# Graph network kernel: edge stage brought out bank by bank, its runs in four portions, one product padded to 256 columns

**Trace summary.** How to read it: one execution, slowest core, us unless ns; L and a number is a source line. 1 busy time by engine, 2 the same in 40 slices (tenths; PEclk the granted TensorE clock), 3 DMA queues, 4 the chain that set the end, 5 groups by cost and what they waited for, 6 DMA issues and landing times. The chain is left out here.

```text
span 4583.5 us, 76007 instructions
## 1 busy us (share of the span) xinstructions
PE 3669.7 (80%) x15511; PEld 2500.2 (55%) x15511; DVE 3184.0 (69%) x7621; ACT 2090.6 (46%) x5506; POOL 2529.0 (55%) x2708
## 2 busy tenths in 40 slices
PE   4787787776979995688878888888888888829995
PEld 2566566564459993455555555555555555514443
DVE  4777777776867775356666666666666676679996
ACT  1666666665734443124445545454444545520001
POOL 2777777774011113676667777777777777731110
PEclk8878778787989997777777877777777777769997
DMA  6777777775834443677777777777777777748772
GB/s 162 193 191 190 194 189 192 193 193 182 323 119 131 130 130 117 178 230 227 217 224 228 240 224 240 223 241 228 232 241 222 242 223 238 234 137 333 302 305 86
DMA packets 538298, 953.73 MB, mean 208 GB/s; under 512 B 132321, under 2 KB 336354, under 8 KB 525154
## 3 DMA queue, kind: packets, MB, share of 16 engines
q0 software_dynamic: 115040, 475.92, 32.8%
q1 hardware_dynamic: 344738, 362.52, 28.4%
q10 hardware_dynamic: 78464, 114.72, 6.9%
HBM read 772.44 MB, written 180.39 MB: 208 GB/s over the span
## 5 line engine op out<-in xcount | busy, mean ns | idle before, releaser
L687 POOL DMA_INDIRECT firsto_gs<-ta,firsto_idx x784 | 768.7, 980 | 308.7 <-issue 221.6
L1639 POOL DMA_INDIRECT msg_s<-edgeso_msg,edgeso_to x784 | 768.2, 980 | 284.6 <-issue 229.6
L1632 POOL DMA_INDIRECT edgeso_rows<-tn,edgeso_idx x784 | 754.1, 962 | 247.0 <-issue 236.2
L1709 PE MATMUL edgeso_ps<-edgeso_wt,edgeso_ft 64*128 64x128 f32 x1568 | 474.5, 391 | 355.2 <-ACT edgeso_msg L1874 336.7
L1697 PE MATMUL edgeso_ps<-edgeso_win,edgeso_pick 128*128 128x384 f32 (+2 forms) x2352 | 697.4, 458 | 57.3 <-DVE edgeso_msg L1811 57.3
L1712 PE MATMUL edgeso_ps<-edgeso_we,edgeso_fe 128*128 128x256 f32 (+1 forms) x1960 | 742.6, 491 | 0.0
L1855 ACT ACTIVATE edgeso_run<-edgeso_run,edgeso_weight 128x64 f32<-128x64 f32 x2944 | 716.7, 345 | 0.0
L1709 PEld LDWEIGHTS edgeso_ps<-edgeso_wt,edgeso_ft 64*128 64x128 f32 x1568 | 294.7, 234 | 683.8 <-issue 565.4
L1869 ACT ACTIVATE edgeso_ftr<-edgeso_ps 128x512 f32<-128x512 f32 x392 | 210.0, 579 | 983.1 <-PE edgeso_ps L1697 983.1
L1697 PEld LDWEIGHTS edgeso_ps<-edgeso_win,edgeso_pick 128*128 128x128 f32 x2352 | 496.4, 242 | 221.6 <-issue 144.9
L1776 DVE TENSOR_REDUCE edgeso_part<-edgeso_run 128x128 f32<-128x4096 f32 x49 | 383.1, 7818 | 121.7 <-issue 61.5
(11 more groups left out here) (262 smaller groups left out, 5817.3 us busy)
## 6 DMA issues: line engine op xcount, KB each, us to landing
shared<-edgeso_msg ACTq DMA_DIRECT2D x196, 260.0 KB
firsto_keyrow<-rowf SPq DMA_DIRECT2D x196, 256.0 KB
shared<-firsto_h ACTq DMA_DIRECT2D x196, 256.0 KB
second_h<-shared SPq DMA_DIRECT2D x98, 512.0 KB, 4.8
thirdo_h<-shared SPq DMA_DIRECT2D x196, 256.0 KB, 2.6
edgeso_fe<-in_fe SPq DMA_DIRECT2D x196, 256.0 KB
edgeso_win<-tn SPq DMA_DIRECT2D x196, 192.0 KB
firsto_target<-rowf SPq DMA_DIRECT2D x196, 128.0 KB
```

What stands on the lines that cost most here:

```text
L687: g.indirect_dma_start(gs[k][:, c, :], None, d.ta, bass.IndirectOffsetOnAxis(ap=idx[k][:, c:c + 1], axis=0)).then_inc(got[k], 16)
L1632: g.indirect_dma_start(rows[p][:, c, :], None, d.tn, bass.IndirectOffsetOnAxis(ap=idx[p][:, c:c + 1], axis=0)).then_inc(got[p], 16)
L1639: g.indirect_dma_start(d.msg_of[0], bass.IndirectOffsetOnAxis(ap=to[p][:, c:c + 1], axis=0), msg[0][p][:, c, :], None).then_inc(put[p], 16)
L1709: nc.tensor.matmul(ps[p % 2][:, c, 0:D], ft[p][:, c * P:(c + 1) * P], wt[:, :], start=opens(c, 0), stop=False, skip_group_check=True)
```

**Starting point.**

| | value |
|---|---|
| time, median of 3 runs | 4584.89 us (4579.14 to 4642.22) |
| profiled execution, its own time | 4585.18 us |
| span of the profiled execution | 4583.5 us |
| mean granted TensorE clock | 0.811 |
| PE busy | 3669.7 us (80%) |
| DVE busy | 3184.0 us (69%) |
| ACT busy | 2090.6 us (46%) |
| POOL busy | 2529.0 us (55%) |

**Task.**

```python
src_vec = jnp.concatenate([node_feature[node_i], stf], axis=1)      # 128 + 64
tgt_vec = jnp.concatenate([node_feature[node_j], ef, et], axis=1)   # 128 + 64 + 64
q = jax.nn.relu(src_vec @ Wq + bq).reshape(-1, 2, 64)
k = jax.nn.relu(tgt_vec @ Wk + bk).reshape(-1, 2, 64)
v = (tgt_vec @ Wv + bv).reshape(-1, 2, 64)
att = jnp.sum(q * k, axis=-1) * SCALE
m = jax.ops.segment_max(att, node_i, num_segments=N)
e = jnp.exp(att - m[node_i])
scores = e / jax.ops.segment_sum(e, node_i, num_segments=N)[node_i]
out_emb = jax.ops.segment_sum((scores[:, :, None] * v).reshape(-1, 128), node_i, num_segments=N)
```

**Change tried.** TensorE and ScalarE now hand over the three PSUM banks of a group one at a time: the join raises a semaphore for each bank, ScalarE brings out each bank with two Relu and one Copy (nine instructions in place of three), and the features of a later group wait only for the bank that they open. In three of the four chunks the product of the time features is taken with `wt` widened by 128 zero columns. ScalarE weighs a run in four portions of 8 slots, one for each group of a turn (before: three portions, in groups 1 to 3), VectorE sums each portion by itself (`run_piece`) and adds the four sums in `run_sum`; the scores of the next run now come ahead of the last portion of the previous one.

```diff
+    PIECES = R
+    SLICE = RUN // PIECES
+    BANKS = CG * 3 * D // BANK
-        wt, we = sb("wt", [DE, D]), sb("we", [P, 2 * D])
+        wt, we = sb("wt", [DE, 2 * D]), sb("we", [P, 2 * D])
...
                     if not (isinstance(i, int) and i < SUM):
-                        hold(g, part_ok, i - FETCH - 1, passed)
+                        hold(g, piece_ok, (i - FETCH - 1) * PIECES, passed)
...
+                def free(p, n, c, part, fresh):
+                    if opens(c, part) and not fresh:
+                        pe.wait_ge(tv_ok, (n - 2) * BANKS - (BANKS - 1 - bank(c, part)))
...
-                    last.then_inc(joined, 1)
+                            if (c * 3 + b) % per_bank == 0:
+                                last.then_inc(joined, 1)
...
-                        if not (first(i) and p < 2):
-                            pe.wait_ge(tv_ok, n - 2)
                         for c in range(CG):
-                            nc.tensor.matmul(ps[p % 2][:, c, 0:D], ft[p][:, c * P:(c + 1) * P], wt[:, :],
+                            free(p, n, c, 0, fresh)
+                            wide = D if opens(c, 1) else 2 * D
+                            nc.tensor.matmul(ps[p % 2][:, c, 0:wide], ft[p][:, c * P:(c + 1) * P], wt[:, 0:wide],
                                              start=opens(c, 0), stop=False, skip_group_check=True)
                             for a, b in in_banks(c, 1, 3):
+                                free(p, n, c, a, fresh)
...
+                def run_piece(q, k):
+                    nc.vector.tensor_reduce(parts[:, k, :],
+                                            run[q][:, k * SLICE:(k + 1) * SLICE, 0:D].rearrange("p s f -> p f s"), X,
+                                            ALU.add).then_inc(piece_ok, 1)
+
+                def run_sum(b, n):
+                    v.wait_ge(piece_ok, n * PIECES)
+                    step(v, nc.vector.tensor_reduce(part[:, :], parts[:, :, :].rearrange("p s f -> p f s"), X,
+                                                    ALU.add), part_ok, n)
                     v.wait_ge(old_ok, n)
-                    step(v, nc.vector.tensor_reduce(part[:, :], run[q][:, :, 0:D].rearrange("p s f -> p f s"), X,
-                                                    ALU.add), part_ok, n)
...
-                        if p == 0 and not (isinstance(i, int) and i < SUM):
-                            run_sum(i - SUM, i - SUM + 1, q)
                         if behind and p == 0:
                             run_scores(b, nb, 1 - q, pair * 16 if q else pair * 16 - 16)
+                        if p == 0 and not (isinstance(i, int) and i < SUM):
+                            v.wait_ge(weighed, (nb - 1) * PIECES)
+                            run_piece(q, PIECES - 1)
+                            run_sum(b - 1, nb - 1)
                         if behind and p == 1:
                             run_denominator(b, nb)
+                        if behind and p > 0:
+                            v.wait_ge(weighed, nb * PIECES - PIECES + p)
+                            run_piece(1 - q, p - 1)
                         if p == 2 and not (isinstance(i, int) and i < FETCH):
                             aim(i - FETCH, q)
...
+                def bring(p, n, bank):
+                    part = ps[p % 2].rearrange("p c (t f) -> p (c t) f", t=3)
+                    turned = ftr.rearrange("p c (t f) -> p (c t) f", t=2)
+                    values = msg[0][p][:, :, 0:D]
+                    relus, copies = (
+                        ((((1, 3), (0, 3)), ((0, 0), (1, 1))), (0, 0, 2)),
+                        ((((2, 4), (4, 7)), ((5, 5), (6, 6))), (1, 1, 5)),
+                        ((((7, 7), (9, 9)), ((6, 6), (10, 10))), (2, 3, 8)))[bank]
+                    for (to_a, to_b), (a, b) in relus:
+                        nc.scalar.activation(turned[:, to_a:to_b + 1:2, :], part[:, a:b + 1:3, :], ACT.Relu)
+                    c_a, c_b, a = copies
+                    nc.scalar.activation(values[:, c_a:c_b + 1, :], part[:, a:a + 3 * (c_b - c_a) + 1:3, :], ACT.Copy
+                                         ).then_inc(tv_ok, 1)
...
-                        if p == 1 and behind:
-                            run_weights(i - LATE + 1)
-                        act.wait_ge(joined, n)
...
+                        for bank in range(BANKS):
+                            act.wait_ge(joined, n * BANKS - (BANKS - 1 - bank))
+                            bring(p, n, bank)
                         if not (first(i) and p == 0):
                             store(i, (p - 1) % R, n - 1)
-                        if behind and p > 0:
-                            run_weigh(i - LATE + 1, 1 - q, range((p - 1) * RUN // 3, p * RUN // 3))
+                        if behind and p == 0:
+                            run_weights(i - LATE + 1, (i - LATE) * PIECES)
+                        if behind:
+                            run_weigh(i - LATE + 1, 1 - q, range(p * SLICE, (p + 1) * SLICE))
```

More of the change, by code:

```diff
@@ L1575, in l1_edges_ordered @@
         most, top, fall, corr, wsum, den = (sb(x, [P, HEADS]) for x in ("most", "top", "fall", "corr", "wsum", "den"))
-        part, old = sb("part", [P, D]), sb("old", [P, D])
+        parts, part, old = sb("parts", [P, PIECES, D]), sb("part", [P, D]), sb("old", [P, D])
         ps = [pb(f"ps{p}", [P, CG, 3 * D]) for p in range(2)]
@@ L1583, in l1_edges_ordered @@
         (at_f_ok, aimed, off_ok, score_ok, most_ok, top_ok, under_ok, weight_ok, wsum_ok, den_ok, state_ok, old_ok,
-         weighed, part_ok, block_ok) = (
+         weighed, weighed_tail, piece_ok, part_ok, block_ok) = (
             sem(x) for x in ("at_f_ok", "aimed", "off_ok", "score_ok", "most_ok", "top_ok", "under_ok", "weight_ok",
-                             "wsum_ok", "den_ok", "state_ok", "old_ok", "weighed", "part_ok", "block_ok"))
+                             "wsum_ok", "den_ok", "state_ok", "old_ok", "weighed", "weighed_tail", "piece_ok", "part_ok", "block_ok"))
         idx_in, f_in, t_in, got, put, stored = (
@@ L1593, in _ @@
             def _(sp):
-                sp.dma_start(wt[:, :], d.wt).then_inc(w_in, 16)
+                sp.dma_start(wt[:, 0:D], d.wt).then_inc(w_in, 16)
                 sp.dma_start(we[:, :], d.we).then_inc(w_in, 16)
-                sp.wait_ge(zero_ok, 1)
+                sp.wait_ge(zero_ok, 2)
                 for w in range(2):
@@ L1616, in body @@
                         if not first(i):
-                            hold(sp, joined, n - R, passed_sp)
+                            hold(sp, joined, (n - R) * BANKS, passed_sp)
                         base = sp.value_load(m.bases[0:1, ds(n - 1, 1)], min_val=0, max_val=N)
@@ L1670, in _ @@
                 for b in range(T - FETCH, LAST_BLOCK + 1):
-                    g.wait_ge(part_ok, b - 1)
+                    g.wait_ge(piece_ok, (b - 1) * PIECES)
                     fetch(b, b % 2)
@@ L1678, in _ @@
                 pe.wait_ge(w_in, 32)
+                pe.wait_ge(zero_ok, 1)
                 per_bank = BANK // D
@@ L1689, in in_banks, with bank @@
                     return zip([a] + cut, cut + [b])
+                def bank(c, part):
+                    return (c * 3 + part) // per_bank
+                def free(p, n, c, part, fresh):
+                    if opens(c, part) and not fresh:
+                        pe.wait_ge(tv_ok, (n - 2) * BANKS - (BANKS - 1 - bank(c, part)))
                 def join(p, n):
@@ L1704, in body @@
                         n = i * R + p + 1
+                        fresh = first(i) and p < 2
                         pe.wait_ge(f_in[p], i * 48 + 48)
-                        if not (first(i) and p < 2):
-                            pe.wait_ge(tv_ok, n - 2)
                         for c in range(CG):
-                            nc.tensor.matmul(ps[p % 2][:, c, 0:D], ft[p][:, c * P:(c + 1) * P], wt[:, :],
+                            free(p, n, c, 0, fresh)
+                            wide = D if opens(c, 1) else 2 * D
+                            nc.tensor.matmul(ps[p % 2][:, c, 0:wide], ft[p][:, c * P:(c + 1) * P], wt[:, 0:wide],
                                              start=opens(c, 0), stop=False, skip_group_check=True)
                             for a, b in in_banks(c, 1, 3):
+                                free(p, n, c, a, fresh)
                                 last = nc.tensor.matmul(ps[p % 2][:, c, a * D:b * D], fe[p][:, c * P:(c + 1) * P],
@@ L1722, in _ @@
             def _(v):
+                nc.vector.memset(wt[:, D:2 * D], 0.0).then_inc(zero_ok, 1)
                 nc.vector.memset(zero[:, :], 0.0).then_inc(zero_ok, 1)
@@ L1761, in run_denominator, with run_weigh @@
                                             ALU.add).then_inc(state_ok, 1)
-                def run_weigh(q):
+                def run_weigh(q, n):
                     for x in range(2):
                         half = slice(x * RUN // 2, (x + 1) * RUN // 2)
-                        last = nc.vector.tensor_tensor(
```

(47 more changed lines are left out.)

**Estimate beforehand.** The prediction took GpSimd's stream of indirect DMAs to bound the edge stage, not TensorE. Of at most about 113 us it expected 95 realised: 4585 - 95 = 4490 us, range 4465 to 4555.

**After the run.** Faster: a run takes 3.0% less time than it did.

| | before | after |
|---|---|---|
| median | 4590.02 us (4579.14 to 4642.22, 4 runs) | 4463.24 us (4459.4 to 4463.66, 4 runs) |
| ratio, 95% interval | | 0.970 (0.963 to 0.977) |
| profiled execution, its own time | 4585.18 us | 4462.88 us |
| span | 4583.5 us | 4461.2 us |
| mean granted TensorE clock | 0.811 | 0.860 |

A forecast was written before the change was run, and what follows sets the result against it.

The forecast's parts named there:

- GpSimd as the limit of the changed kernel: Edge stage: the loop loses some 4 of 44.4 us, falling below GpSimd's 42 us, so GpSimd takes over as limit.
- at most about 113 us can be won: Edge stage: 1617 indirect DMAs at 1.345 us take 2175 us; without waits 2062, so at most about 113 us.
- The discount on top, 95 of 113: Edge stage: of the 113 us that could be won, 95 were expected to be realised.
- the kernel before as bound by GpSimd, with VectorE's lateness as the one loss: Edge stage: GpSimd's indirect DMAs fill 285 of 300 us; the rest is almost all 17.9 us waiting for VectorE's address.
- closed loop: Edge stage: VectorE writes the address late, and waits 22.8 us for rows gathered late because GpSimd waited; the change shortens it.
- that wait of 1.7 us: TensorE waiting for ScalarE, 1.7 us a group: bringing out by banks takes most of it.
- their added small sum: VectorE's run sum in portions: an added small sum near 0.7 us, as the reduces of 512 elements.
- the long sum: VectorE's 7.8 us sum ahead of the address: only three quarters, with an added small sum, would still stand there.
- the padding at 0.95 us a group: Padded product of the time features: costs TensorE 6 x 0.16 = 0.95 us a group, less than the wait it loses.
- The forecast's way to a slower kernel: TensorE's wait stays, its clock does not gain, half the padding lands: 4678 us; slower by over 2% had chance 0.06.
- its half of 186 us: Padding, 186 us over 196 groups: half lands on the path, 4585 + 93 = 4678 us.

**Why the prediction came close, and which steps failed.**

The kernel took 4463.24 us where 4490 with a range of 4465 to 4555 had been forecast, 2 us below the range: 127 us won against the 4590.02 us measured beside it, not 95.

**The main cause of the outcome.** Before, TensorE and ScalarE passed each group to one another whole, and TensorE's matmuls stood 1.7 us a group while ScalarE brought the group out, 337 us over the stage. With its matmuls (1787 us) and 57 us of waiting for VectorE that fills TensorE's stage: this loop was the limit, and GpSimd, which issues the indirect DMAs, was idle 138 us more than now because what it needed came late. Handing over the PSUM banks one by one takes the 337 us away, and GpSimd's DMAs, 1.27 us each, become the limit. That is enough: alone it gives 4456.4 us, all of the gain. Summing the run in portions is nearly enough too: alone it gives 4482.5 us. Together they give no more, as both end at GpSimd's rate. The padding gives nothing.

**Right: GpSimd as the limit of the changed kernel.** The prediction took GpSimd's stream of DMAs, some 1.28 us each, for the floor, though TensorE had the larger busy share. In the changed kernel 235 of them fill 300 us, and the four variants that hand over by banks, different as they are, lie within 7 us of one another (4456.4 to 4463.2). The Trainium skill ("Perfetto Trace Analysis", section "Identifying the Most-Contended Engine") warns that the busy share of matmuls is a poor measure of how near TensorE is to its limit. The trace agrees: TensorE was the limit at 82% busy in the stretch before, and is not at 80% after, while GpSimd went from 72 to 76% and became the limit. That section also says that for GpSimd the busy share is a fair measure; the measurement differs, for here 76% is full, since the 0.30 us between two issues are not counted as busy.

**The failed step in size: "at most about 113 us can be won".** This ceiling was worked out from 300 us in which GpSimd waited 17.9 us for the address and 2.1 for messages. Over the whole stage the messages cost 55.0 us, so the stretch was one of the better ones: from 2100 to 2400 us only 212 DMAs were issued, not 223, with 19.9 us of waiting for messages. Over the whole stage GpSimd was idle 656.6 us, 171 more than the usual 0.30 for each of 1617 DMAs; in the changed kernel 33 of these are left, most of them at the stage's two ends. The idle time that went was 138 us, 8 came back as longer DMAs. The discount on top, 95 of 113, had no ground either: in the steady part nothing of the wait stayed.

```profile
2100.00:2400.00 300.00, 240.98 (x761) 155.33 (x761) 192.60 (x281) 136.38 (x488) 205.93 (x212) 0.74 0.72 218
```

```profile
2100.00:2400.00 300.00, 240.89 (x865) 142.16 (x865) 215.87 (x335) 175.88 (x736) 228.38 (x236) 0.87 0.80 245
```

(The same stretch before and after. After, 236 are issued here as elsewhere.)

**The failed step in cause: the kernel before as bound by GpSimd, with VectorE's lateness as the one loss.** The prediction held that GpSimd and not TensorE limits the stage, that almost all of its lost time is the wait for the address from VectorE, and that this wait belongs to a closed loop between the two (GpSimd late with gathered rows, VectorE late with the address). But with the address written three groups earlier in the kernel before, that wait vanished, the wait for messages grew from 55 to 215 us, and the kernel was 1.2% slower. And the sum in one piece costs nothing once banks are handed over (4462.7 us). TensorE's time in the edge stage shows what was missed (us; the waits are those of the matmuls' own rows, and the last group's own time comes on top of the first column):

| kernel | first to last product | matmuls busy | waits for ScalarE | waits for VectorE | granted clock |
|---|---|---|---|---|---|
| before | 2174.5 | 1786.7 | 336.7 | 57.3 | 0.77 |
| before, address earlier | 2235.2 | 1826.8 | 336.7 | 77.9 | 0.75 |
| portions alone | 2064.0 | 1721.8 | 336.8 | 14.9 | 0.80 |
| banks alone | 2044.4 | 1574.6 | 0 | 477.4 | 0.83 |
| the whole change | 2045.3 | 1640.0 | 0 | 421.1 | 0.88 |
| whole groups, padding, portions | 2508.4 | 2178.5 | 336.6 | 0.5 | 0.69 |

In the kernel before, the three parts fill the stage: TensorE is at work, or waits for ScalarE to bring out the group it has just joined, and little else. The prediction counted that wait of 1.7 us as something that a shorter loop would save, not as part of the loop that set the pace. From the timeline before, TensorE starts a group at 3020.84, 3029.34 and 3041.07 us, and each start ends a wait for ScalarE:

```profile
3020.84 0.46 PE L1709 MATMUL edgeso_ps<-edgeso_wt,edgeso_ft 64*128 64x128 f32 x2 [1.76 <-ACT edgeso_msg L1874]
...
3029.34 0.48 PE L1709 MATMUL edgeso_ps<-edgeso_wt,edgeso_ft 64*128 64x128 f32 x2 [1.67 <-ACT edgeso_msg L1874]
...
3030.38 0.75 PE L1709 MATMUL edgeso_ps<-edgeso_wt,edgeso_ft 64*128 64x128 f32 x2
...
3041.07 0.46 PE L1709 MATMUL edgeso_ps<-edgeso_wt,edgeso_ft 64*128 64x128 f32 x2 [1.76 <-ACT edgeso_msg L1874]
...
3046.24 7.82 DVE L1776 TENSOR_REDUCE edgeso_part<-edgeso_run 128x128 f32<-128x4096 f32 x1 [2.67 <-issue]
...
3049.66 0.46 PE L1709 MATMUL edgeso_ps<-edgeso_wt,edgeso_ft 64*128 64x128 f32 x2 [1.76 <-ACT edgeso_msg L1874]
...
3058.31 4.25 PE L1697 MATMUL edgeso_ps<-edgeso_win,edgeso_pick 128*128 128x384 f32 x12 [2.16 <-DVE edgeso_msg L1811]
...
3064.32 0.46 PE L1709 MATMUL edgeso_ps<-edgeso_wt,edgeso_ft 64*128 64x128 f32 x2 [1.76 <-ACT edgeso_msg L1874]
```

Two groups take 20.2 us, so a turn of four would take 40.5 if nothing disturbed it, against 41.7 that GpSimd needs (2045.3 us by 49 turns in the changed kernel) and 44.4 that a turn took. The sum of 7.8 us is such a disturbance: here VectorE was in it from 3046.24 to 3054.06, came late to its next group, and TensorE's join waited 2.16 us for it at 3058.31, in a group of 14.7 us. The portions take out most of this (their added small sum takes 1.04 us, where 0.7 was expected): the waits for VectorE fall by 42 us, and the same matmuls take 65 us less at a higher granted clock, together 107 of the 110 us by which the stage gets shorter. The wait for ScalarE stays at 337 us. Banks take that wait out and give the loop so much room that it then waits for VectorE. So the long sum did harm, as the prediction said, but on TensorE's loop; the size came near because the floor after the change was GpSimd's all the same. Why the granted clock rises when the waits for VectorE go stays open; no run isolates it.

**Missed: what the padding does.** The prediction put the padding at 0.95 us a group, less than the wait that TensorE loses. It did no harm only because the wait went too. With the hand-over for whole groups the padding cost 435 us (4482.5 to 4917.3), 2.2 us a group and more than twice the 0.95 us. The extra columns are one part: two products start 0.73 us apart at 128 columns and 1.15 at 256 when the clock is at 1.2 GHz, three times a group. The other is the clock, 0.80 without and 0.70 with padding in the stretch: a group in which it stays high takes 8.6 us without padding and 9.25 with, one in which it falls 11.7 and 14.0, and without padding a little over half of the groups are of the slow kind, with padding three of four. The forecast's way to a slower kernel, where the padding lands on the path, was real; its half of 186 us was far too small, and it needed the hand-over to stay whole, which it did not.

**What to carry to other kernels.**

When an engine's idle time is put down to one late signal, ask what that engine would wait for next: moving the signal moved the wait. Add up each engine's busy time and its waits by what ended them: where work and the wait for the engine's own result to be taken away fill the stage, as on TensorE here, that loop sets the pace, whatever the busy share. Two remedies for a stage whose loops are almost equally long may each win nearly everything and together nothing more, so try each alone before keeping both; here the hand-over by banks alone, without padding and portions, is at least as fast as the whole change. Work out a ceiling from the totals over the whole stage, not from one good stretch.

**What the runs showed of the hardware.**

- Extra columns were dearer at the lower level of TensorE's clock: two products of 256 columns took 0.67 to 0.70 us at 2.4 GHz and 1.22 us at 1.2 GHz, and adding padding where TensorE's loop set the pace lowered the mean clock of the stretch from 0.80 to 0.70. Where the loop had room the same padding went with a higher clock, 0.87 and not 0.84, and the time did not move. The Trainium skill ("TensorE: Matmul & The Clock Gate", Part 1) says that the throttled clock is the default and activity releases it; the trace agrees in part: the low level comes after a wait (a matmul pair goes from 0.48 to 0.75 us 1 us after the wait that ended at 3029.34), though not after each (the group from 3020.84 to 3029.34 stayed high), and more matmul work did not by itself hold the clock up: PE was busy 258 us of 300 at 0.70, and 239 us at 0.87.
- The time for GpSimd to issue a gather or a scatter hardly differed between the kernels: 0.96 to 0.99 us on average, plus 0.30, in all eight, while the DMA engines' share of the stretch went from 0.66 to 0.81.
- Nine ScalarE instructions of 128 or 256 columns (0.26 to 0.39 us each) in place of three of 512 (0.58 to 0.61) raised ScalarE's busy time by 122 us over the kernel (2090.6 to 2212.8), and cost nothing at the end, as ScalarE did not set the pace.
